# One-core attention and feed-forward layer: the small attention products gathered into six runs a group

**Trace summary.** One profiled execution on the slowest core, in us unless ns is written; L12 is line 12 of the kernel. 1 busy time (PEld: TensorE's weight loads), 2 busy tenths in 40 slices (PEclk: granted clock), 3 DMA queues, 4 the chain that ended last, 5 costly groups with the idle time before them and its releaser, 6 DMA issues.

```text
span 1597.1 us, 50997 instructions
## 1 busy us (share of the span) xinstructions
PE 1581.5 (99%) x22928; PEld 785.2 (49%) x22928; DVE 1094.3 (69%) x1797; ACT 708.0 (44%) x865; POOL 329.9 (21%) x286
## 2 busy tenths in 40 slices
PE   8999999999999999999999999999999999999999
PEld 4544544545455454544545445454554545445454
DVE  8897757857577575766757578575775757667573
ACT  5355516345253452625435163452534526254351
POOL 2031221212212122131212212122121221312120
PEclk9999999999999999999999999999999999999999
DMA  8122020021200102011020200202002020110200
GB/s 335 31 53 54 29 54 29 2 54 29 54 28 23 58 5 54 29 45 38 2 54 29 54 28 3 53 29 54 29 22 52 12 53 29 39 44 2 54 2 28
DMA packets 94410, 66.98 MB, mean 42 GB/s; under 512 B 73584, under 2 KB 73584, under 8 KB 93680
## 3 DMA queue, kind: packets, MB, share of 16 engines
q1 hardware_dynamic: 94192, 63.72, 14.4%
HBM read 29.10 MB, written 16.78 MB: 29 GB/s over the span
## 4 chain that ended last, share of the span: by engine, by line
PE 93%; DVE 3%; DMA 1%; issue 1%; ACT 1%; POOL 0%; SPq 0%; DVEq 0%; ACTq 0%; POOLq 0%
PE proj L352 29%; PE ud L368 27%; PE ud L409 26%; PE sc L380 5%; PE ov L391 5%; PE proj L338 1%; DMA region<-in_L_ffn_w_down_dram 1%; DMA region<-in_L_attn_W_qkv_dram 1%; ACT wq L919 0%; DVE region L579 0%; DVE region L713 0%; POOL wq L1104 0%; DMA xT<-xs 0%; DVE region L581 0%; DVE wq L651 0%
## 5 line engine op out<-in xcount | busy, mean ns | idle before, releaser
L352 PE MATMUL proj<-wq,xT 128*128 128x512 f16 x2160 | 495.6, 379 | 1.3 <-DVE wq L556 1.3
L368 PE MATMUL ud<-xT,wuT 128*128 128x512 f16 x2048 | 475.0, 380 | 2.8 <-ACT wq L965 2.8
L409 PE MATMUL ud<-wdT,region 128*128 128x512 f16 x2048 | 452.2, 379 | 1.0 <-DMA wdT<-region 1.0
L352 PEld LDWEIGHTS proj<-wq,xT 128*128 128x128 f16 x2160 | 211.3, 98 | 256.4 <-DVE wq L556 1.8
L409 PEld LDWEIGHTS ud<-wdT,region 128*128 128x128 f16 x2048 | 197.9, 98 | 233.4 <-DMA wdT<-region 1.5
L368 PEld LDWEIGHTS ud<-xT,wuT 128*128 128x128 f16 x2048 | 193.0, 98 | 227.9 <-issue 6.0
L1104 POOL TENSOR_TENSOR region<-region 128x512 f32<-128x512 f32 x105 | 133.5, 1271 | 780.6 <-DVE region L720 780.6
L965 ACT ACTIVATE region<-ud 128x512 f32<-128x512 f32 x240 | 143.4, 597 | 320.2 <-PE ud L368 319.6
L713 DVE SCALAR_TENSOR_TENSOR region<-region 128x1024 f16<-128x1024 f32 x120 | 147.0, 1225 | 167.4 <-ACT region L980 167.4
L651 DVE SCALAR_TENSOR_TENSOR region<-proj,ln,bias 128x512 f32<-128x512 f32 x180 | 134.5, 747 | 85.4 <-PE proj L352 85.4
L765 DVE SCALAR_TENSOR_TENSOR region<-ud,hn,region 128x512 f32<-128x512 f32 x64 | 47.9, 748 | 160.9 <-PE ud L409 160.3
(11 more groups left out here) (127 smaller groups left out, 1197.6 us busy)
## 6 DMA issues: line engine op xcount, KB each, us to landing
out_dram<-region SPq DMA_DIRECT2D x64, 256.0 KB, 2.2
x_next<-in_L_attn_x_dram SPq DMA_DIRECT2D x15, 1024.0 KB, 5.4
region<-in_L_ffn_w_up_dram SPq DMA_DIRECT2D x4, 1024.0 KB, 13.6
region<-in_L_ffn_w_down_dram SPq DMA_DIRECT2D x4, 1024.0 KB, 7.9
region<-in_L_attn_W_qkv_dram SPq DMA_DIRECT2D x3, 1024.0 KB, 9.6
x_next<-in_L_attn_x_dram SPq DMA_DIRECT2D x4, 256.0 KB, 5.6
xT<-xs SPq DMA_TRANSPOSE x60, 3.3
bias<-in_L_attn_b_qkv_dram SPq DMA_DIRECT2D x1, 768.0 KB, 7.1
```

The costliest lines, as they stand in the source:

```text
L352: last = pe.matmul(proj[n % 2][:], xT[:, part, c, i * P:(i + 1) * P], wq16[:, wpart, c, col * C:(col + 1) * C], start=(k == 0), stop=(k == ...
L368: last = pe.matmul(ud[f % 2][:], wuT[:, c, f * P:(f + 1) * P], xT[:, part, c, :], start=(c == 0 and part == 0), stop=(c == CC - 1 and part ...
L409: last = pe.matmul(ud[i % 2][:], hT[:, part, f, i * P:(i + 1) * P], wdT[:, f, :], start=(f == 0 and part == 0), stop=(f == FC - 1 and part ...
```

**Starting point.**

| What | Value |
|---|---|
| Time, median of 3 runs | 1598.17 us (1596.56 to 1599.16) |
| The profiled execution: its own time, and its span | 1598.8 us, 1597.1 us |
| PE busy with matmuls | 1581.5 us (99%), 22928 records |
| PE granted clock, mean of the span | 0.999 |
| DVE busy | 1094.3 us (69%) |
| ACT, POOL busy | 708.0 us (44%), 329.9 us (21%) |
| Shares of the chain that ended last, by engine | PE 93%, DVE 3%, the rest 1% or less each |
| Shares of that chain on PE, by line | L352 projections 29%, L368 up 27%, L409 down 26%, L380 scores 5%, L391 weigh 5% |

**Reference program.**

```python
def attn(x, W_qkv, b_qkv):                 # 16 heads of 32
    q, k, v = split(x @ W_qkv + b_qkv)     # each [token, 16, 32]
    q = q * SCALE
    k = softmax(k, axis=-1)
    a = einsum('bnhd,bngd->bnhg', q, k)    # 16 x 16 for each token
    return einsum('bnhg,bngd->bnhd', a, v)

def ffn(x, w_up, w_down):
    # ternary_linear: x / (rms(x) + eps) @ (sign(w) where |w| > 0.5 mean|w|)
    h = gelu(ternary_linear(x, w_up))      # 512 -> 2048
    return ternary_linear(h, w_down)       # 2048 -> 512

xn = layernorm(x)
out = x + attn(xn) + ffn(xn)
```

**Modification.** In the 15 later groups the eight blocks become six runs, three for tiles 0 and 1 and three for tiles 2 and 3. A run holds 84, 84 or 88 small products (168, 168 or 176 records); its blocks are cut in the middle where needed, and the waits of a block stand at the block's first product, which is now in the middle of a run in three places of each three runs. The scores and the result get a second PSUM bank each, the turned operands four buffers, and the small sum of squares goes to a projection bank. The masks and output turns on DVE move accordingly. The number of products stays the same, and so does the first group's order.

```diff
-        bufs_later = {**carve(region, attention), **carve(region[:, CC * 3 * C + FC * C:], hidden)}
+        turned = ((TILES, OCT, D), F32)
+        bufs_later = {**carve(region, {**{n: attention[n] for n in ("kr", "qr", "vr", "v1", "af")}, "VT": turned}),
+                      **carve(region[:, up_pos_at:], {"KT": turned, "QT": turned}),
+                      **carve(region[:, CC * 3 * C + FC * C:], hidden)}
...
+        sc = [sc_bank[:], tp[0][:].bitcast(F32).rearrange("p (n d) -> p n d", n=OCT)]
+        ov = [ov_bank[:], tp[1][:].bitcast(F32).rearrange("p (n d) -> p n d", n=OCT)]
+        def buf(s, i):
+            return i % 2 if isinstance(s, int) and s == 0 else i
+        def bank(s, i):
+            return 0 if isinstance(s, int) and s == 0 else i % 2
...
-        ss_bank = tp32[0][:, 0:16]
+        ss_bank = proj[0][:, 0:16]
...
-            def scores(s, i):
-                pe.wait_ge(consts_made, 4)
-                pe.wait_ge(kT_ready, 4 * s + i + 1)
-                pe.wait_ge(qT_ready, 4 * s + i + 1)
-                wait_if_any(pe, af_ready, 4 * s + i)
-                for n in range(OCT):
+            def scores(s, i, octets=range(OCT)):
+                if octets.start == 0:
+                    pe.wait_ge(consts_made, 5)
+                    pe.wait_ge(kT_ready, 4 * s + i + 1)
+                    pe.wait_ge(qT_ready, 4 * s + i + 1)
+                    wait_if_any(pe, af_ready, 4 * s + i if s <= 1 and i == 0 or s == 0 else 4 * s + max(i - 1, 0))
+                b = buf(s, i)
+                for n in octets:
                     for q in range(4):
                         own = slice(D * q, D * (q + 1))
-                        last = pe.matmul(sc[own, n], at(s, "KT")[own, i % 2, n], at(s, "QT")[own, i % 2, n], start=True, stop=True)
-                last.then_inc(sc_done, 1)
+                        last = pe.matmul(sc[bank(s, i)][own, n], at(s, "KT")[own, b, n], at(s, "QT")[own, b, n],
+                                         start=True, stop=True)
+                if octets.stop == OCT:
+                    last.then_inc(sc_done, 1)
...
+            def run(s, a, part):
+                if part == 0:
+                    scores(s, a)
+                    scores(s, a + 1, range(0, 5))
+                elif part == 1:
+                    scores(s, a + 1, range(5, OCT))
+                    weigh(s, a, range(0, 10))
+                else:
+                    weigh(s, a, range(10, OCT))
+                    weigh(s, a + 1)
...
             def turn_sums(s):
                 pe.wait_ge(ss_rows, s + 1)
+                pe.wait_ge(proj_out, 12 * s + 12)
...
                         down(s, i, g)
-                        if i == 0 and g == 3 and not (isinstance(s, int) and s == 0):
-                            scores(s, 3)
                         if i == 1 and g == 0:
                             turn_sums(s)
-                        if i == 1 and g == 3 and not (isinstance(s, int) and s == 0):
-                            weigh(s, 3)
+                        if s > 0 and (i, g) in ((0, 2), (1, 2), (2, 2)):
+                            run(s, 2, i)
...
                 for n in range(4):
                     project(s, n, 0, 1)
-                    if n >= 1:
-                        scores(s, n - 1)
+                    if n == 2:
+                        run(s, 0, 0)
                     up(s, 4 * n)
+                    if n == 3:
+                        run(s, 0, 2)
                     project(s, n, 1, 0)
                     up(s, 4 * n + 1)
                     project(s, n, 2, 2)
-                    if n >= 1:
-                        weigh(s, n - 1)
+                    if n == 2:
+                        run(s, 0, 1)
                     up(s, 4 * n + 2)
                     up(s, 4 * n + 3)
...
                     k_first(s, n)
+                    if n == 2:
+                        mask(s, 0)
                     if n >= 1:
-                        mask(s, n - 1)
                         h_squares(s, 2 * n - 1)
...
                     h_squares(s, 2 * n)
-                    if n >= 1:
-                        out_turn(s, n - 1)
-                        add_x(s, n - 1)
+                    if n == 2:
+                        mask(s, 1)
+                    if n == 3:
+                        out_turn(s, 0)
+                        add_x(s, 0)
+                        out_turn(s, 1)
+                        add_x(s, 1)
                 h_parts(s, 7)
                 h_squares(s, 7)
...
-                mask(s, 3)
+                mask(s, 2)
                 sum_rows(s)
...
                     normalise(s + 1, 1)
-                out_turn(s, 3)
-                add_x(s, 3)
+                mask(s, 3)
                 if more:
                     normalise(s + 1, 2)
                     normalise(s + 1, 3)
                 final(s, 1)
+                out_turn(s, 2)
+                add_x(s, 2)
+                out_turn(s, 3)
+                add_x(s, 3)
                 final(s, 2)
                 final(s, 3)
```

More of the change, by code:

```diff
@@ L154, in layer_kernel @@
         tp = [psum(f"tp{n}", [P, 2 * GT], F16) for n in range(2)]
-        sc = psum("sc", [P, OCT, D], F32)
-        ov = psum("ov", [P, OCT, D], F32)
+        sc_bank = psum("sc", [P, OCT, D], F32)
+        ov_bank = psum("ov", [P, OCT, D], F32)
+        sc = [sc_bank[:], tp[0][:].bitcast(F32).rearrange("p (n d) -> p n d", n=OCT)]
[4 more added lines that the diff above has]
+            return 0 if isinstance(s, int) and s == 0 else i % 2
         tp32 = [tp[n][:].bitcast(F32) for n in range(2)]
         flat = {"tp0": tp32[0], "tp1": tp32[1], "ud0": ud[0][:], "ud1": ud[1][:],
-                "sc": sc[:].rearrange("p a b -> p (a b)"), "ov": ov[:].rearrange("p n d -> p (n d)")}
+                "sc": sc[0].rearrange("p a b -> p (a b)"), "ov": ov[0].rearrange("p n d -> p (n d)")}
         x_banks = [flat[n] for n in ("tp0", "tp1", "ud0", "ud1")]
@@ new lines, in scores, with weigh @@
+                if octets.stop == OCT:
+                    last.then_inc(sc_done, 1)
+            def weigh(s, i, octets=range(OCT)):
+                if octets.start == 0:
+                    pe.wait_ge(consts_made, 5)
+                    pe.wait_ge(af_ready, 4 * s + i + 1)
+                    pe.wait_ge(vT_ready, 4 * s + i + 1)
+                    wait_if_any(pe, o1_ready, 4 * s + i if s <= 1 and i == 0 or s == 0 else 4 * s + max(i - 1, 0))
+                b = buf(s, i)
+                for n in octets:
@@ L389, in weigh @@
                     for q in range(4):
                         own = slice(D * q, D * (q + 1))
-                        last = pe.matmul(ov[own, n], at(s, "af")[own, i % 2, n], at(s, "VT")[own, i % 2, n], start=True, stop=True)
-                last.then_inc(av_done, 1)
+                        last = pe.matmul(ov[bank(s, i)][own, n], at(s, "af")[own, i % 2, n], at(s, "VT")[own, b, n],
+                                         start=True, stop=True)
+                if octets.stop == OCT:
+                    last.then_inc(av_done, 1)
@@ L673, in k_turn @@
                 dve.wait_ge(kn_ready, 4 * s + i + 1)
-                wait_if_any(dve, sc_done, 4 * s + max(i - 1, 0))
-                dve.transpose(at(s, "KT")[:, i % 2].rearrange("p n (g u) -> p g n u", u=2),
+                wait_if_any(dve, sc_done, 4 * s if s > 0 else max(i - 1, 0))
+                dve.transpose(at(s, "KT")[:, buf(s, i)].rearrange("p n (g u) -> p g n u", u=2),
                               at(s, "kr").rearrange("p g (n u) -> p g n u", u=2)).then_inc(kT_ready, 1)
@@ L683, in q_turn @@
                 dve.wait_ge(proj_out, 12 * s + 3 * i + 2)
-                wait_if_any(dve, sc_done, 4 * s + max(i - 1, 0))
-                dve.transpose(at(s, "QT")[:, i % 2].rearrange("p n (h u) -> p h n u", u=2),
+                wait_if_any(dve, sc_done, 4 * s if s > 0 else max(i - 1, 0))
+                dve.transpose(at(s, "QT")[:, buf(s, i)].rearrange("p n (h u) -> p h n u", u=2),
                               at(s, "qr").rearrange("p h (n u) -> p h n u", u=2)).then_inc(qT_ready, 1)
@@ L696, in v_turn @@
                 dve.wait_ge(v1_ready, 4 * s + i + 1)
-                wait_if_any(dve, av_done, 4 * s + max(i - 1, 0))
-                dve.transpose(at(s, "VT")[:, i % 2].rearrange("p n (a b) -> p n a b", b=2),
+                wait_if_any(dve, av_done, 4 * s if s > 0 else max(i - 1, 0))
+                dve.transpose(at(s, "VT")[:, buf(s, i)].rearrange("p n (a b) -> p n a b", b=2),
                               at(s, "v1").rearrange("p (g n u) -> p n g u", g=HEADS, u=2)).then_inc(vT_ready, 1)
@@ L704, in mask @@
                 wait_if_any(dve, av_done, 4 * s + max(i - 1, 0))
-                dve.tensor_tensor(at(s, "af")[:, i % 2], sc[:], same_token[:].unsqueeze(1).broadcast_to([P, OCT, D]),
+                dve.tensor_tensor(at(s, "af")[:, i % 2], sc[bank(s, i)], same_token[:].unsqueeze(1).broadcast_to([P, OCT, D]),
```

(2 more changed lines are left out.)

**Predicted.** PE, busy 99% of the span at a granted clock of 0.999, was taken to bound the kernel; 1598.2 us less 6.3 us for fewer runs plus 1.6 us for waits gave 1593.5 us, range 1589.5 to 1599.0 us.

**Effect.** Run time went up by 4.6%.

The changed kernel takes 1671.30 us (median of four runs, 1670.14 to 1674.42) against 1598.34 us before: 1.0463 times as long, interval 1.0451 to 1.0475, so 73 us slower. The forecast was 1593.5 us, with a range up to 1599.0 us.

The account below looks back on a forecast made before the run.

Parts of the forecast that it names:

- PE bounds the kernel; only its own sequence counts: Later groups: PE busy 99% of the span, no gap between matmuls, so only shortening PE's own sequence shortens the time.
- Two runs fewer in each of 15 groups save 30 x 0.21 = 6.3 us: Changes between large and small products: going in costs 0.10 us, coming out about 0.11 us; fewer of them save 6.3 us.
- No new wait of PE on DVE: DVE's reordered masks and turns: idle time of 1.25 and 4.32 us ahead of heavier places, so no new PE wait expected.
- The waits within a run cost 0.02 us each, 1.6 us in all: Long-satisfied waits now inside runs, six a group: estimated about 0.02 us each, 1.6 us over 90.
- The strongest way to the other side: Block boundaries within runs: 0.10 us each, 9.0 us over 90 against 6.3 us, about 1600.9 us; chance of slower 0.12.
- The sum holds nothing else: Whole kernel: 1598.2 - 6.3 + 1.6 = 1593.5 us, with no further term.
- A rate of 9 ns a record: Small products within a block: the 128 records go at some 9 ns each.
- The clock stays at 0.999: PE's granted clock: 0.999 in the kernel before, with no term for a change.

**Why the prediction was wrong.**

The main cause of the 73 us: the six long runs of small products in each group outrun the fetch of the instructions of TensorE (PE). PE's code comes in pages of 256 instructions (46,254 records of PE against 180 packets of the instruction queue). A block of 64 small products is 256 instructions and takes 1.1 us; a run of 84 or 88 is 338 or 354 and often holds two page starts. Of the 90 runs, 34 held two. There were 26 stops of 0.5 to 3.0 us, 44.7 us in all, every one at a page start, 21 within such runs and five just behind a run; before there was none in these groups. Each of the 26 ended 1.2 to 1.5 us after a packet of instructions had landed. With the eight single blocks put back and everything else of the change kept, the kernel took 1602.5 us against 1597.5 us before, with no stop beyond 1.1 us and at a clock of 0.999 again. With page starts moved by idle instructions, the stops went where the moved starts were: 45 within the runs in one case; none within them in the other, where 30 stood just behind the runs. So neither DVE nor the shared banks, nor the length of a run without its page starts, makes them.

The Trainium skill bears on this: "Runtime: NRT & Kernel Launch", section "Instruction fetch mechanics", has instruction memory refilled in 16 KiB blocks of 256 instructions, the next fetched while the current one executes, at a cost it calls "mostly hidden". The trace agrees on the size (180 packets, 2.95 MB), and on "hidden" for the kernel before. For a stretch of 338 instructions within 1.6 us it disagrees: up to 3.0 us show. The 2048 instructions of memory that the same section of the Trainium skill states for PE are not borne out either, since PE ran dry 256 instructions after a page start; its remark there that this memory is only two lines of 16 KiB fits better.

Point by point:

- *PE bounds the kernel; only its own sequence counts.* Right. That is why each stop of PE shows in full.
- *Two runs fewer in each of 15 groups save 30 x 0.21 = 6.3 us.* Right in size. Summed over all later groups, the starts between a large and a small product took 51.9 us before and 39.0 us after, 12.9 us less; 30 more pairs of large products take 6.5 us of that back, so 6.4 us were saved.
- *No new wait of PE on DVE.* Right. No such wait stands in the later groups.
- *The waits within a run cost 0.02 us each, 1.6 us in all.* Mis-sized, by more than seven times. No row and no run shows the 0.02 us (and 90 of them would be 1.8 us). From block to block within a run PE took about 0.156 us, some 0.148 us more than between two small records, so 90 of them are 13 us. With the waits put at the run's start the gap fell to 15 ns or less. The strongest way to the other side that the prediction named, 0.10 us for each boundary and 1600.9 us in all, was this mechanism and still too small. This alone turns the saving of 6.4 us into a loss of 7 us.
- *The sum holds nothing else.* This is the step that failed. A rate of 9 ns a record was carried over to a longer run, as if PE could go on at it for any length, and the fetch of instructions had no term. In its place the trace shows 26 stops at page starts, about 44 us, and the lower clock behind them, 19 us. The block of 128 records was a stretch just one page long, and it says nothing of what comes after the page. 128 records are 256 instructions, 180 packets of 16 KB stood on the profile page of the kernel before, and its trace has some 46,000 instructions of PE: the number that mattered could have been worked out from them.
- *The clock stays at 0.999.* The prediction took it as given. It fell to 1.2 GHz in 11 stretches, 37.5 us in all, half of which is lost, 19 us. Each of them begins 1.8 to 3.5 us after the start of a stop of 1.8 us or longer, and no run without a stop brought one, so the fall follows the stops and not the length of the runs. Six other stops of that length brought no fall.

The sum of what was measured: 6.4 us saved, 13 us for the waits, about 44 us for stops and 19 us for the clock make 70 of the 73 us. Some 3 us more lie between small products within a block, away from the page starts (132.5 us in the later groups against 130.0 us before); what slows them there is not shown. The single blocks on the new order of work were still 5 us slower than the kernel before, for which one block in most groups, slowed by 0.1 to 0.35 us, is the larger part; its cause stays open.

**What to carry to other kernels.**

In a written-out program, count the instructions of a dense stretch, not only its time: here a stretch of one page (256 instructions) was free in the kernel before, with two stops in 120, 1.1 and 0.3 us, when the single blocks were put back, and one of a page and a third cost up to 3.0 us and then the clock. Joining small products to save a change of 0.21 us is worth trying only as far as the stretch stays within a page, and with the waits ahead of the stretch: there they cost nothing, between small products 0.15 us each. The saving of 6.4 us itself was read from the trace; no kernel here was faster than the one before. A wait put down to "issue" in the middle of a block without waits is a reason to look at where the instruction pages start.

**What the runs showed of the hardware.**

- Two page starts within a run did little harm where the first stood in the run's first 17 instructions (one stop in six such runs, 0.97 us; none in 30 runs of the kernels with moved page starts, where it stood at 7 or 10). From 39 on every such run stopped, by 0.6 to 3.0 us: 18 runs of the changed kernel, 45 of one with moved page starts. Up to 37 the packet began 0.2 to 4.2 us before PE started on the page, from 45 on 0.7 to 1.8 us after it: the earlier the first start lies, the more of the fetch falls into the large products ahead of the run.
- A semaphore wait that is long satisfied is free between large products (216 ns from start to start with one, with two and without) and costs 0.15 us between small ones (156 ns from start to start with one, 15 ns or less once it stood ahead of the run). An increment is not free even between large ones: 43 ns each.
- In the 26 stops the packet began 0.9 us after PE started on the page before (the median; from 0.6 us ahead of it to 1.8 us behind), its transfer took 0.9 to 1.5 us, and PE went on another 1.2 to 1.5 us after it had landed. The page before thus took PE about 3.4 us (the median), stop included, against 1.25 us without a stop. Why some packets began later or took longer than others was not tried.
